# Residual rows copied into the output by eight transfers beside the MLP, routing steps in single instructions, fillers in other places and numbers

## The chip, the cores and the metric

The kernel runs on one core of a Trainium2 chip. The metric is the device time of one execution in microseconds (us); the median of three runs is given. A difference under 0.2% (0.8 us) can't be told from no change here.

## What is computed

A vision tower over 16 images (B = 16) of 38 tokens (S = 38: a class token, the tokenizer's own, 36 patches) and 256 features. It has two layers; each is a mixer and a mixture of experts, and after each the input is added back. What the change touches is the end of the second attention and the last mixture of experts, an expert-choice MLP (shown shortened, per image):

```python
# x: (16, 38, 256) after the second attention; residual in the outer sum
n = layernorm(x)                                     # the MLP's input
p = softmax(n @ choice_w.T)                          # (b, 38, 8): token -> expert
value, index = top_k(p.transpose, 38 * 2 // 8)       # each expert picks 9 tokens of each image
picked = gather(n, index)                            # (b, 8, 9, 256)
y = silu(picked @ w1[e]) @ w2[e]                     # 8 experts, 256 -> 512 -> 256
out = x + scatter_add(y * value, index)              # (16, 38, 256)
```

## The kernel before

Everything is one program per engine, written out by hand in the order in which it runs; engines are tied by semaphores. The features lie on partitions (`h`, 2 chunks of 128 features, 16 x 38 tokens), and most products are matmuls with 304 columns, half of the images. PSUM has eight banks: four (`four`, also called acc) that stages use as they like, and four in a ring. `PSUM_TILES` lists every tile in the order of its filling; `open_tile` takes the next bank of the ring and lets TensorE wait until the tile that was four places ahead in the ring has been read (`dve_evac`, `act_evac` count the reads). Tiles in `IN_ACC` live in `four` and wait for nothing there. `keep_busy(n)` writes n matmuls of constants (128x512, bfloat16) whose result nobody reads.

The stages of the last 80 us, in TensorE's order:

1. The second attention. `scores2` and `weighted2` are made of 32x32 matmuls (L1100, L1111): `weighted2(four, 0, j)` for the first four heads' groups, then a loop of `FILL2` = 14 fillers of 192 columns (L1142), then `weighted2(p, 1, j)` into the ring tiles pv2. Each `weighted2` waits for `prob2t_done`, VectorE's transposes (L2099) behind GpSimd's scaling (L2311). ScalarE and VectorE read pv2 (L1629, L2124), and the output projection L1156 follows, whose second half needs them.
2. Routing. Tokens stand on partitions here, in six groups `GRP` of three images (114 rows, four groups) or two images (76 rows, two groups). TensorE makes `route` (logits and mean, L1180) and `meansq3` (L1188). VectorE and ScalarE then make the softmax and the norm on tiny tiles; each step is two instructions, one for the four groups of 114 rows and one for the two of 76 rows, as in `for r, a, b in both: V.tensor_tensor(...)`. `settle` makes VectorE wait for its own last result.
3. `tokens_of(g2)` (L1197) turns the tokens to rows; ScalarE normalizes them into `x_tok` (L1648). `probs_t` (L1209) turns the probabilities to one row per image and expert. VectorE copies them (`pt`, L2190), finds the nine largest by `max` of 8, `match_replace`, a second `max`, a copy of its first value (L2198) and a second `match_replace`, and ranks them (L2194 to L2202; `rank_done`). TensorE turns values and ranks back (L1218 to L1222, tile `rank_t`), and VectorE compares the ranks with 1 to 9 (`pick`, L2208, two halves, `pick_done`).
4. Gather: 12 matmuls L1234 of `x_tok` with `pick`, read by VectorE (L2219). GpSimd makes `pickw` (L2316), from which TensorE makes `scatter_t` (L1245).
5. MLP: per expert two `hid` tiles (L1259), ScalarE's silu (L1663), one `y` tile (L1270), read by VectorE (L2226). The weights come in loads of 512 KB on SyncE's queue (L648) into six buffers, three experts ahead.
6. `tokens` and `scattered` (L1279, L1288) put the result into `four`, VectorE copies each bank into `res` (L2230) and SyncE stores it.

The residual is added on TensorE: `residual(k)` (L1170), 8 matmuls with the identity, writes x of four images into bank `four[k]`, and `scattered` accumulates on it. The four calls stand in TensorE's order at `residual(0)` behind `tokens_of(1)`, `residual(1)` ahead of `rank_t`, `residual(2)` between `rank_t` and the gather, and `residual(3)` between the gather and `scatter_t`.

Of the kernel before, what the change touches and what calls it, by code (L numbers as in the profile page):

```python
# [33 lines left out]
T = B * S  # L34
# [12 lines left out]
RC = 64  # L47
# [29 lines left out]
def psum_order():  # L77
# [119 lines left out]
    add("act", "x_tok", 1)  # L197
    add("dve", "probs_t")
    add("act", "x_tok", 2)
    add("dve", "rank_t")  # L200
    for g in BY_HALF:
        add("dve", "gather", g)
# [16 lines left out]
IN_ACC.update({("v2", g): g for g in range(3)})  # L219
RING_TILES = [t for t in PSUM_TILES if t[0] not in IN_ACC]  # L220
# [44 lines left out]
FILL2 = 14  # L265
# [7 lines left out]
def build(nc, io):  # L273
    with ExitStack() as ctx:
# [148 lines left out]
        x_tok = y_tok.rearrange("p b n -> p (b n)")[:, 0:6 * D].rearrange("p (g n) -> p g n", g=6)  # L423
        y_t = cut(KC * B * E3 * CAP, "p (k b e c) -> p k b e c", k=KC, b=B, e=E3)
# [4 lines left out]
        top8, next8, ninth = (cut(8) for _ in range(3))  # L429
# [113 lines left out]
        res_done = sem("res_done")  # L543

# [111 lines left out]
        def _(pe):  # L656
# [506 lines left out]
            def residual(k):  # L1163

                for p in range(2):
                    for kc in range(KC):
                        for t in range(2):
                            b = 4 * k + 2 * p + t
                            at = kc * T + b * S
                            mm(four[k][64 * t:64 * t + 64, D * p + 128 * kc:D * p + 128 * kc + 128],  # L1170
                               h_all[:, at:at + 64], ident, start=(p == 0 and kc == 0), stop=True, skip_group_check=True)
# [47 lines left out]
            mm(p[0:GMAX, 128:256], constb("ident")[0:GMAX, 0:GMAX], constb("other_image")[0:GMAX, :],  # L1219
               start=False, stop=True, skip_group_check=True)  # L1220
# [3 lines left out]
            residual(2)  # L1224
            first = open_tile("gather", 0)
            pe.wait_ge(act_evac, evacuated("x_tok", 2))
            for g in BY_HALF:
                t0, r = GRP[g]
                pe.wait_ge(pick_done, t0 // HT + 1)
# [53 lines left out]
            def scattered(b2):  # L1283
                pe.wait_ge(act_evac, evacuated("y_tok", b2))
                k, p = b2 // 2, b2 % 2
                for t in range(2):
                    b = 2 * b2 + t
                    last = mm(four[k][64 * t:64 * t + 64, D * p:D * p + D], scatter_t[0:72, b * S:b * S + 64],  # L1288
                              y_tok[0:72, b, :], start=False, stop=True, skip_group_check=True)
                if p:  # L1290
                    last.then_inc(res_filled, 1)

            pe.wait_ge(act_evac, evacuated("scatter_t", 1))
# [9 lines left out]
        def _(act):  # L1303
# [353 lines left out]
            for e in range(E3):  # L1657
                for f2 in range(2):
# [4 lines left out]
                    A(hid[e % 2][:, n * f2:n * f2 + n], bank("hid", e, f2)[:, 0:n], ACT.Silu).then_inc(act_evac, 1)  # L1663
            for b2 in range(8):
# [7 lines left out]
        def _(dve):  # L1672
# [462 lines left out]
            by_group = lambda p, a, b: p[:, a * RC:b * RC].rearrange("p (g n) -> p g n", n=RC)  # L2135
            p = bank("route")
            for r, a, b in both:
                last = V.tensor_reduce(psum3[0:r, a:b, 0], by_group(p[0:r], a, b)[:, :, 0:E3], AXX, ALU.max)
            settle(last)
            for r, a, b in both:  # L2140
                V.tensor_tensor(pwork[0:r, a:b, :], by_group(p[0:r], a, b)[:, :, 0:E3],
                                psum3[0:r, a:b, :].to_broadcast([r, b - a, E3]), ALU.subtract)
            for r, a, b in both:
                last = V.tensor_copy(mean3[0:r, a:b], by_group(p[0:r], a, b)[:, :, E3])
# [3 lines left out]
            for r, a, b in both:  # L2148
                last = V.tensor_tensor(offset3[0:r, a:b], mean3[0:r, a:b], mean3[0:r, a:b], ALU.mult)
            settle(last)  # L2150
            dve.wait_ge(tiles_filled, filled("meansq3"))
            for r, a, b in both:
                last = V.tensor_tensor(var3[0:r, a:b], by_group(bank("meansq3")[0:r], a, b)[:, :, 0],
                                       offset3[0:r, a:b], ALU.subtract)
# [4 lines left out]
            for r, a, b in both:  # L2159
# [3 lines left out]
            for r, a, b in both:  # L2163
                last = V.scalar_tensor_tensor(offset3[0:r, a:b], mean3[0:r, a:b], -1.0, rstd3[0:r, a:b],
                                              ALU.mult, ALU.mult)
            last.then_inc(offset3_done, 1)
            dve.wait_ge(exp3_done, 1)
            for r, a, b in both:
                last = V.tensor_reduce(psum3[0:r, a:b, 0], pwork[0:r, a:b, :], AXX, ALU.add)
            settle(last)  # L2170
            for r, a, b in both:
                last = V.reciprocal(psum3[0:r, a:b, :], psum3[0:r, a:b, :])
            settle(last)
            for r, a, b in both:
                last = V.tensor_tensor(probs[0:r, a:b, :], pwork[0:r, a:b, :],
                                       psum3[0:r, a:b, :].to_broadcast([r, b - a, E3]), ALU.mult)
            settle(last)
            image_of = const("image_of").rearrange("p (g b) -> p g b", g=6)
            for r, a, b in both:
                n, images_of = b - a, 8 if a == 0 else 4  # L2180
                last = V.tensor_tensor(pspread[0:r, a:b, 0:images_of * E3].rearrange("p g (b e) -> p g b e", e=E3),
                                       probs[0:r, a:b, :].unsqueeze(2).to_broadcast([r, n, images_of, E3]),
                                       image_of[0:r, a:b, 0:images_of].unsqueeze(3).to_broadcast([r, n, images_of, E3]),
                                       ALU.mult)
            last.then_inc(spread_done, 1)
# [3 lines left out]
            p = bank("probs_t")  # L2189
            V.tensor_copy(pt[:, 0:GMAX].rearrange("p (i s) -> p i s", i=3),  # L2190
                          p[:, 0:S].unsqueeze(1).to_broadcast([128, 3, S])).then_inc(dve_evac, 1)
            dve.wait_ge(dve_evac, evacuated("probs_t"))
            p_be = pt[:, 0:S]
# [259 lines left out]
```

## Time and profile before

| | us |
|---|---|
| median of 3 runs | 413.68 (413.22 to 413.84) |
| the profiled execution | 415.8 |
| its span, first to last instruction | 413.5 |
| TensorE matmuls busy | 387.8 (94%) |
| VectorE, ScalarE, GpSimd busy | 281.1, 193.8, 82.5 |

The profiled execution is one run of its own; it takes 2.3 us more than its span. All places below are in us from the start of that span. TensorE is nearly always busy, so a stage is read by what TensorE waits for in it. The mean granted clock of TensorE is 0.991 of full speed.

### The profile page before, as it was taken

The page shows a single profiled execution, that of the slowest core. Times are in us where ns is not written, and L with a number is a line of the kernel's source. Part 1 is how long each engine was busy: PE and PEld are TensorE (multiplying, and loading weights), DVE is VectorE, ACT ScalarE, POOL GpSimd, SP SyncE. Part 2 cuts the span into 40 slices and gives each one's busy share as a digit, 9 for nine tenths or more (in the row PEclk, how much of TensorE's full clock was granted, in tenths as well). Part 3 has the DMA queues.
Part 4 walks back from the last instruction along what each step waited for, and adds up shares of the span by engine and source line. Part 5 has one row for each costly group of instructions (what it writes and reads, how often), then busy time and mean ns, then how long its engine had stood idle before and what let it go on. Part 6 is the DMA issues. An engine that isn't in the chain of part 4 may idle for free.

```text
span 413.5 us, 8856 instructions
## 1 busy us (share of the span) xinstructions
PE 387.8 (94%) x3524; PEld 338.0 (82%) x3524; DVE 281.1 (68%) x572; ACT 193.8 (47%) x449; POOL 82.5 (20%) x57
## 2 busy tenths in 40 slices
PE   8999889999999789999999999998899979899996
PEld 5677788888888458889989999998895867799993
DVE  0496367857797987769984997799598686540112
ACT  1487676446777447761424354135305553422123
POOL 0344054606663512410000002000000040020000
PEclk9999999999999999999999999999899998999999
DMA  8916210100110010694442366265100000006812
GB/s 292 355 45 204 77 52 0 52 2 26 53 52 28 1 51 8 188 287 136 123 118 81 88 188 183 52 188 205 44 2 0 3 3 5 2 2 197 267 46 101
DMA packets 15401, 39.37 MB, mean 95 GB/s; under 512 B 2617, under 2 KB 3769, under 8 KB 15233
## 3 DMA queue, kind: packets, MB, share of 16 engines
q1 hardware_dynamic: 13776, 37.58, 29.0%
q10 hardware_dynamic: 1584, 1.23, 0.9%
q8 instruction: 28, 0.46, 0.5%
q14 instruction: 13, 0.10, 0.1%
HBM read 37.60 MB, written 1.20 MB: 94 GB/s over the span
## 4 chain that ended last, share of the span: by engine, by line
PE 82%; DVE 8%; ACT 4%; issue 3%; POOL 2%; DVEq 0%; ACTq 0%
PE ring L744 11%; PE ring L745 9%; PE ring L746 9%; PE acc L744 5%; PE acc L745 5%; PE acc L746 5%; PE ring L1259 4%; PE ring L1270 4%; PE ring L734 3%; PE ring L873 2%; PE acc L679 2%; PE ring L802 2%; ACT region_x L1443 2%; PE ring L995 1%; POOL w_lo L2257 1%
## 5 line engine op out<-in xcount | busy, mean ns | idle before, releaser
L744 PE MATMUL ring<-hn_hi,w_hi 128*128 128x304 f32 x256 | 82.0, 320 | 2.0 <-POOL w_lo L2257 1.6
L745 PE MATMUL ring<-hn_lo,w_hi 128*128 128x304 f32 x256 | 77.3, 302 | 0.0
L746 PE MATMUL ring<-hn_hi,w_lo 128*128 128x304 f32 x256 | 76.9, 301 | 0.0
L744 PE MATMUL acc<-act_hl,w_hi 128*128 128x304 f32 x160 | 49.9, 312 | 4.2 <-POOL act_hl L2290 2.4
L744 PEld LDWEIGHTS ring<-hn_hi,w_hi 128*128 128x128 f32 x256 | 48.2, 188 | 6.8 <-POOL w_lo L2257 1.9
L745 PE MATMUL acc<-act_hl,w_hi 128*128 128x304 f32 x160 | 48.7, 305 | 0.0
L746 PE MATMUL acc<-act_hl,w_lo 128*128 128x304 f32 x160 | 48.4, 303 | 0.0
L745 PEld LDWEIGHTS ring<-hn_lo,w_hi 128*128 128x128 f32 x256 | 48.1, 188 | 0.0
L746 PEld LDWEIGHTS ring<-hn_hi,w_lo 128*128 128x128 f32 x256 | 48.2, 188 | 0.0
L2257 POOL TENSOR_TENSOR w_lo<-raw,w_hi 128x1024 fp32r<-128x1024 f32 (+1 forms) x16 | 36.6, 2297 | 43.7 <-ACT w_hi L1369 43.6
L1997 DVE TENSOR_TENSOR act_hl<-region_x 128x1216 fp32r<-128x1216 f32 x32 | 44.8, 1418 | 0.3
L744 PEld LDWEIGHTS acc<-act_hl,w_hi 128*128 128x128 f32 x160 | 30.5, 191 | 6.5 <-issue 5.2
L1369 ACT ACTIVATE w_hi<-raw 128x1024 fp32r<-128x1024 f32 (+1 forms) x30 | 29.8, 1006 | 4.9 <-DMA raw<-in_pieces 4.9
L745 PEld LDWEIGHTS acc<-act_hl,w_hi 128*128 128x128 f32 x160 | 30.5, 191 | 0.0
L746 PEld LDWEIGHTS acc<-act_hl,w_lo 128*128 128x128 f32 x160 | 30.5, 191 | 0.0
L1825 DVE SCALAR_TENSOR_TENSOR region_x<-region_x,ring 128x304 f32<-128x304 f32 x32 | 14.8, 470 | 19.6 <-ACT region_x L1410 19.5
L1968 DVE COPY_PREDICATED region_x<-region_x,ring 128x304 f32<-128x304 int32 x56 | 25.0, 493 | 2.6 <-PE ring L746 2.6
L1508 ACT ACTIVATE region_x<-region_x 114x456 f32<-114x456 f32 (+1 forms) x16 | 7.2, 452 | 40.3 <-DVE region_x L1939 40.3
L2226 DVE COPY region_x<-ring 128x288 f32<-128x288 f32 x8 | 3.7, 458 | 30.8 <-PE ring L1270 30.8
L1443 ACT ACTIVATE region_x<-ring,region_x 114x114 f32<-114x114 f32 (+1 forms) x96 | 23.2, 373 | 0.0
L2282 POOL TENSOR_TENSOR region_x<-region_x,minus_half 128x16 f32<-128x16 f32 x6 | 20.5, 3409 | 8.9 <-DVE region_x L1792 8.9
L1521 ACT ACTIVATE region_x<-region_x 114x114 f32<-114x114 f32 (+1 forms) x48 | 14.7, 369 | 14.1 <-DVE region_x L1950 13.9
(309 smaller groups left out, 771.4 us busy)
## 6 DMA issues: line engine op xcount, KB each, us to landing
raw<-in_pieces SPq DMA_DIRECT2D x26, 512.0 KB, 4.0
region_x<-onehot_rows SPq DMA_DIRECT2D x56, 152.0 KB, 4.0
region_x<-in_mlp SPq DMA_DIRECT2D x9, 512.0 KB, 4.6
raw<-in_mlp SPq DMA_DIRECT2D x7, 512.0 KB, 3.9
region_x<-in_patches SPq DMA_DIRECT2D x6, 288.0 KB, 5.4
csb<-in_csb SPq DMA_DIRECT2D x1, 1514.0 KB, 13.6
raw<-in_pieces SPq DMA_DIRECT2D x4, 256.0 KB, 3.1
out<-region_x SPq DMA_DIRECT2D x4, 256.0 KB, 2.0
```

The source lines that it names most:

```text
L744: mm(out, w[0][cols_w], x[0][cols_x], start=start, stop=False)
L745: mm(out, w[0][cols_w], x[1][cols_x], start=False, stop=False)
L746: return mm(out, w[1][cols_w], x[0][cols_x], start=False, stop=stop)
L1259: last = mm(p[:, i * n:(i + 1) * n], w_mlp[m % 6][:, at:at + 128], x_in[:, kc, e], start=(kc == 0), stop=(kc == KC - 1))
L1270: last = mm(p[:, mc * n:(mc + 1) * n], w_mlp[m % 6][:, at:at + 128], hid[(e - 1) % 2][:, f * n:(f + 1) * n], start=(f == 0), stop=(f == 3))
L1369: A(w_hi[:, n % SPLIT, 0:width], raw[:, n % RAW, 0:width], ACT.Copy).then_inc(hi_done, 1)
L1443: last = A(decay[i][0:r, x * r:(x + 1) * r], bank("decay", c, i)[0:r, x * r:(x + 1) * r], ACT.Exp, bias=cum[0:r, gi, hd:hd + 1])
L1825: V.scalar_tensor_tensor(dst[:, hf * HT:(hf + 1) * HT], tanh_qk[i], 1.0, bank(name, c, hf)[:, 0:HT], ALU.add, ALU.mult).then_inc(dve_evac, 1)
L1968: V.copy_predicated(vt[:, half], chosen[j % MASKS][:, half].bitcast(I32), data).then_inc(dve_evac, 1)
L1997: V.tensor_tensor(act_hl[:, :, o:o + T], gout_hl, chosen[i % MASKS].unsqueeze(1).to_broadcast([128, 2, T]), ALU.mult).then_inc(masked, 1)
L2257: G.tensor_tensor(w_lo[:, n % SPLIT, 0:width], raw[:, n % RAW, 0:width], w_hi[:, n % SPLIT, 0:width].bitcast(F32), ALU.subtract).then_inc( ...
L2282: G.tensor_tensor(gstd[l % 2], gvar[l % 2], minus_half[:, :], ALU.pow).then_inc(gstd_done, 1)
```

## The change

- The four `residual` calls go. Instead ScalarE copies the rows that `tokens_of` made, not normalized, into `h_rows` (6 activations behind its x_tok ones), and behind the silus of expert 1 it issues 8 transfers SBUF to SBUF (two images each, 38 partitions x 2 x 256) from `h_rows` into `res`. `scattered` starts fresh sums, and VectorE's last step is `four[k] + res` instead of a copy. Two waits for the transfers (`rows_moved`) stand ahead of the `y_tok` reads on ScalarE and of the last step on VectorE.
- The x_tok tiles move from the ring into `four`; all three `tokens_of` stand together, and `keep_busy(4)` ahead of and `keep_busy(6)` behind `probs_t`.
- Each routing step is one instruction for all six groups. Two small matmuls of constants ahead of L1180 write the rows of `route` and `meansq3` that the groups of 76 rows leave out.
- VectorE's search reads `probs_t` in PSUM; its copy `pt` is made behind the ranks; the ninth value is found by one `tensor_reduce`. The turned values get a tile of their own, `value_t`.
- `FILL2` is 24 instead of 14, and the fillers wait for the first pv2 bank alone.

```diff
-    add("dve", "probs_t")
     add("act", "x_tok", 2)
+    add("dve", "probs_t")
     add("dve", "rank_t")
+    add("dve", "value_t")
...
+IN_ACC.update({("x_tok", g): g for g in range(3)})
...
-FILL2 = 14
+FILL2 = 24
+FILL3 = 6
...
-            p = [open_tile("pv2", qd) for qd in range(4)]
+            p = [open_tile("pv2", 0)]
             for _ in range(FILL2):
                 mm(p[0][:, 320:512], constb("ident"), constb("select")[:, 0:192], start=True, stop=True)
+            p += [open_tile("pv2", qd) for qd in range(1, 4)]
...
             route, meansq = open_tile("route"), open_tile("meansq3")
+            for p in (route, meansq):
+                mm(p[:, 4 * RC:6 * RC], constb("ident"), constb("select")[:, 0:2 * RC], start=True, stop=True)
...
-            tokens_of(0)
-            tokens_of(1)
-            residual(0)
+            for g2 in range(3):
+                tokens_of(g2)
+            keep_busy(4, four[3])
...
-            tokens_of(2)
+            keep_busy(FILL3, four[3])
             p = open_tile("rank_t")
-            residual(1)
-            pe.wait_ge(dve_evac, evacuated("probs_t"))
-            mm(p[0:GMAX, 0:128], pt[:, 0:GMAX], ident, start=True, stop=True)
...
-            residual(2)
+            p = open_tile("value_t")
+            pe.wait_ge(dve_evac, evacuated("probs_t"))
+            mm(p[0:GMAX, 0:128], pt[:, 0:GMAX], ident, start=True, stop=True).then_inc(tiles_filled, 1)
...
-            residual(3)
             pe.wait_ge(pickw_done, 1)
...
-                              y_tok[0:72, b, :], start=False, stop=True, skip_group_check=True)
+                              y_tok[0:72, b, :], start=True, stop=True)
...
-            for r, a, b in ((GMAX, 0, 4), (76, 4, 6)):
-                last = A(pwork[0:r, a:b, :], pwork[0:r, a:b, :], ACT.Exp)
-            last.then_inc(exp3_done, 1)
+            A(pwork[0:GMAX], pwork[0:GMAX], ACT.Exp).then_inc(exp3_done, 1)
...
+            for g in range(6):
+                r = GRP[g][1]
+                A(h_rows[0:r, g, :], bank("x_tok", g // 2)[0:r, D * (g % 2):D * (g % 2) + D],
+                  ACT.Copy).then_inc(rows_copied, 1)
...
+                if e == 1:
+                    act.wait_ge(rows_copied, 6)
+                    for g in (0, 1, 4):
+                        t0, r = GRP[g]
+                        for i in range(r // S):
+                            b = t0 // S + i
+                            t, at = b % 2, D * (b // 2)
+                            out_rows = res.rearrange("p k (q n) -> p (k q) n", q=2)[64 * t:64 * t + S]
+                            step = 2 if g < 2 else 1
+                            nc.scalar.dma_start(out_rows[:, b // 2:b // 2 + 5:4, :],
+                                                h_rows[S * i:S * i + S, g:g + step + 1:step, :]).then_inc(rows_moved, 16)
+            act.wait_ge(rows_moved, 16 * B // 2)
...
-            for r, a, b in both:
-                last = V.tensor_tensor(pwork[0:r, a:b, :], pwork[0:r, a:b, :],
-                                       rstd3[0:r, a:b].unsqueeze(2).to_broadcast([r, b - a, E3]), ALU.mult)
+            last = V.tensor_tensor(pwork[0:GMAX, :, :], pwork[0:GMAX, :, :],
+                                   rstd3[0:GMAX].unsqueeze(2).to_broadcast([GMAX, 6, E3]), ALU.mult)
...
-            settle(V.max(out=next8, in_=rest8))
-            dve.wait_ge(ninth_set, 1)
-            settle(V.tensor_copy(ninth[:, 0:1], next8[:, 0:1]))
+            settle(V.tensor_reduce(ninth[:, 0:1], rest8, AXX, ALU.max))
...
+            V.tensor_copy(pt[:, 0:GMAX].rearrange("p (i s) -> p i s", i=3),
+                          p_be.unsqueeze(1).to_broadcast([128, 3, S])).then_inc(dve_evac, 1)
             dve.wait_ge(tiles_filled, filled("rank_t"))
...
+            dve.wait_ge(rows_moved, 16 * B // 2)
             for k in range(4):
                 dve.wait_ge(res_filled, k + 1)
-                V.tensor_copy(res[:, k, :], four[k][:, :]).then_inc(res_done, 1)
+                V.tensor_tensor(res[:, k, :], four[k][:, :], res[:, k, :], ALU.add).then_inc(res_done, 1)
```

TensorE's order at the fillers, with what each row waits for. Before:

```order
L1111 MATMUL acc<-region_x 32x64 [waits prob2t_done]
L1111 MATMUL acc<-region_x 32x64 x18
L1142 MATMUL ring<-csb 128x192 [waits dve_evac]
L1142 MATMUL ring<-csb 128x192 x13
L1111 MATMUL ring<-region_x 32x64 [waits prob2t_done]
L1111 MATMUL ring<-region_x 32x64 x18
```

And now, where L1149 is the filler and L1118 `weighted2`:

```order
L1118 MATMUL acc<-region_x 32x64 [waits prob2t_done]
L1118 MATMUL acc<-region_x 32x64 x18
L1149 MATMUL ring<-csb 128x192 [waits dve_evac]
L1149 MATMUL ring<-csb 128x192 x23
L1118 MATMUL ring<-region_x 32x64 [waits dve_evac,prob2t_done]
L1118 MATMUL ring<-region_x 32x64 x18
```

The rows ahead of the fillers are the same instructions as before; the fillers are ten more, and the waits for the other three banks moved behind them.

TensorE from the turned tokens to `scatter_t`. Before (L1197 tokens, L1170 `residual`, L1209 `probs_t`, L1218 to L1222 `rank_t`, L1234 gather):

```order
L1197 MATMUL ring<-cst,h 114x128 x8
L1170 MATMUL acc<-cst,h 64x128 x8
L1209 MATMUL ring<-cst,region_x 32x38 x8
L1197 MATMUL ring<-cst,h 76x128 x4
L1170 MATMUL acc<-cst,h 64x128 x8
L1218 MATMUL ring<-cst,region_x 114x128
L1219 MATMUL ring<-csb 114x128
L1222 MATMUL ring<-cst,region_x 114x128
L1170 MATMUL acc<-cst,h 64x128 x8
L1234 MATMUL ring<-region_x 128x216 x4
```

And now (L686 `keep_busy`, L1216 and L1219 `rank_t`, L1223 `value_t`, L1236 gather):

```order
L1197 MATMUL acc<-cst,h 114x128 x8
L1197 MATMUL acc<-cst,h 76x128 x4
L686 MATMUL acc<-csb 128x512 x4
L1209 MATMUL ring<-cst,region_x 32x38 x8
L686 MATMUL acc<-csb 128x512 x6
L1216 MATMUL ring<-csb 114x128
L1219 MATMUL ring<-cst,region_x 114x128
L1223 MATMUL ring<-cst,region_x 114x128
L1236 MATMUL ring<-region_x 128x216 x4
```

Between the ranks (L1219) and the gather stands one matmul, where before there stood the eight of `residual(2)`.

## Rows read from the trace of the kernel before

**Rows 1.** The page: the instruction queue; shares of the chain that ended last.
```profile
q8 instruction: 28, 0.46, 0.5%
...
PE 82%; DVE 8%; ACT 4%; issue 3%; POOL 2%; DVEq 0%; ACTq 0%
```

**Rows 2.** Timeline around the fillers L1142: start, length, engine, line, count, idle before and releaser.
```profile
336.94 1.69 PE L1111 MATMUL acc<-region_x 32*32 32x64 f32 x128 [0.78 <-issue]
336.94 1.53 PEld L1111 LDWEIGHTS acc<-region_x 32*32 32x32 f32 x127 [0.93 <-issue]
337.10 0.82 DVE L2085 TENSOR_TENSOR region_x<-ring,region_x 128x640 f32<-128x640 f32 x1
...
340.62 1.81 DVE L2099 STREAM_TRANSPOSE region_x<-region_x 128x640 f32<-128x640 f32 x3 [0.53 <-POOL region_x L2311]
...
340.91 2.01 PE L1142 MATMUL ring<-csb 128*128 128x192 bf16 x14 [2.28 <-issue]
...
342.85 2.82 PE L1111 MATMUL ring<-region_x 32*32 32x64 f32 x152
...
345.71 1.58 ACT L1629 ACTIVATE region_x<-ring,vec 128x160 f32<-128x160 f32 x4 [5.45 <-PE ring L1111]
```

**Rows 3.** Windows: busy (x count) of PE, PEld, DVE, ACT, POOL; PEclk; DMA share; GB/s.
```profile
338.00:339.00 1.00, 0.63 (x54) 0.47 (x37) 0.90 (x3) 0.98 (x2) 0.00 (x0) 1.00 0.09 16
341.40:344.70 3.30, 3.30 (x105) 2.91 (x107) 2.08 (x7) 0.00 (x0) 0.49 (x1) 0.50 0.03 7
343.00:344.00 1.00, 1.00 (x58) 1.00 (x58) 0.54 (x2) 0.00 (x0) 0.00 (x0) 0.50 0.00 0
```

**Rows 4.** Timeline of the routing: four of its steps on VectorE and ScalarE.
```profile
355.76 0.28 DVE L2160 TENSOR_TENSOR region_x<-region_x 114x32 f32<-114x32 f32 x2 [0.51 <-ACT region_x L1639]
...
356.07 0.34 ACT L1642 ACTIVATE region_x<-region_x 114x32 f32<-114x32 f32 x2 [0.34 <-DVE region_x L2160]
...
358.44 0.28 DVE L2190 COPY region_x<-ring 128x114 f32<-128x114 f32 x1 [0.58 <-PE ring L1209]
...
359.51 0.15 DVE L2198 COPY region_x<-region_x 128x1 f32<-128x1 f32 x1
```

**Rows 5.** VectorE from 355 to 361 us by line and shape: xcount, busy, mean ns.
```profile
L2160 DVE TENSOR_TENSOR region_x<-region_x 114x32 f32<-114x32 f32 x1 | 0.2, 193 | 0.5 <-ACT region_x L1639 0.5
```

**Rows 6.** Timeline from the rank matmul to the gather.
```profile
361.22 1.09 PE L1170 MATMUL acc<-cst,h 128*64 128x128 f32 x16
361.33 1.42 DVE L2208 TENSOR_TENSOR region_x<-ring,cst 114x576 f32<-114x576 f32 x2 [0.57 <-PE ring L1222]
...
362.25 4.18 PE L1234 MATMUL ring<-region_x 114*128 114x216 f32 x24
...
363.10 2.18 POOL L2316 TENSOR_TENSOR region_x<-region_x 114x1152 f32<-114x1152 f32 x1 [21.21 <-DVE region_x L2212]
```

**Rows 7.** Timeline of the MLP: weight loads, a silu of expert 1, two matmul groups.
```profile
371.72 4.72 SPq L648 DMA_DIRECT2D region_x<-in_mlp  x3
...
373.69 0.41 ACT L1663 ACTIVATE region_x<-ring 128x288 f32<-128x288 f32 x1 [0.57 <-PE ring L1259]
...
381.33 2.12 PE L1270 MATMUL ring<-region_x,raw 128*128 128x144 f32 x16
...
383.29 2.12 PE L1259 MATMUL ring<-region_x 128*128 128x144 f32 x16
```

**Rows 8.** ScalarE's queue at the start: six issues of transfers, start and length of all.
```profile
0.73 2.87 ACTq L1311 DMA_DIRECT2D region_x<-in_wlin  x6
```

**Rows 9.** SyncE's issues on line L648: ns least/median/most.
```profile
L648 SPq DMA_DIRECT2D region_x<-in_mlp x9: 328/432/1145, 275.2 to 387.8; - x9
```

**Rows 10.** A five-microsecond window of the MLP, columns as in Rows 3.
```profile
375.00:380.00 5.00, 5.00 (x43) 5.00 (x43) 0.89 (x2) 0.82 (x2) 0.00 (x0) 1.00 0.65 206
```

**Rows 11.** The page: issues of weight loads, KB each, us from issue to landing.
```profile
region_x<-in_mlp SPq DMA_DIRECT2D x9, 512.0 KB, 4.6
```

**Rows 12.** Timeline: the last evacuation of the output on VectorE.
```profile
410.36 0.69 DVE L2230 COPY region_x<-acc 128x512 f32<-128x512 f32 x1 [0.17 <-PE acc L1288]
```

More of the change, by code:

```diff
@@ L197, in psum_order @@
     add("act", "x_tok", 1)
+    add("act", "x_tok", 2)
     add("dve", "probs_t")
-    add("act", "x_tok", 2)
     add("dve", "rank_t")
+    add("dve", "value_t")
     for g in BY_HALF:
@@ L428, in build @@
         res = pick_space.rearrange("p (k n) -> p k n", k=4)
-        top8, next8, ninth = (cut(8) for _ in range(3))
+        top8, ninth = (cut(8) for _ in range(2))
+        cut(8)
         rest8, rest9, taken, slot = (cut(S) for _ in range(4))
@@ L543, in build @@
         res_done = sem("res_done")
+        rows_copied = sem("rows_copied")
+        rows_moved = sem("rows_moved")
         def filled(*name):
@@ L1228, in _ @@
                 t0, r = GRP[g]
-                pe.wait_ge(pick_done, t0 // HT + 1)
+                if t0 < HT:
+                    pe.wait_ge(pick_done, 1)
+                else:
+                    pe.wait_ge(dve_evac, evacuated("rank_t"))
                 p = open_tile("gather", g) if g else first
@@ L2147, in _ @@
             dve.wait_ge(ninth_set, 1)
-            for r, a, b in both:
-                last = V.tensor_tensor(offset3[0:r, a:b], mean3[0:r, a:b], mean3[0:r, a:b], ALU.mult)
+            last = V.tensor_tensor(offset3[0:GMAX], mean3[0:GMAX], mean3[0:GMAX], ALU.mult)
             settle(last)
             dve.wait_ge(tiles_filled, filled("meansq3"))
-            for r, a, b in both:
-                last = V.tensor_tensor(var3[0:r, a:b], by_group(bank("meansq3")[0:r], a, b)[:, :, 0],
-                                       offset3[0:r, a:b], ALU.subtract)
+            last = V.tensor_tensor(var3[0:GMAX], by_group(bank("meansq3"))[:, :, 0],
+                                   offset3[0:GMAX], ALU.subtract)
             last.then_inc(dve_evac, 1)
@@ L2166, in _ @@
             last.then_inc(offset3_done, 1)
             dve.wait_ge(exp3_done, 1)
-            for r, a, b in both:
-                last = V.tensor_reduce(psum3[0:r, a:b, 0], pwork[0:r, a:b, :], AXX, ALU.add)
+            last = V.tensor_reduce(psum3[0:GMAX, :, 0], pwork[0:GMAX, :, :], AXX, ALU.add)
             settle(last)
-            for r, a, b in both:
-                last = V.reciprocal(psum3[0:r, a:b, :], psum3[0:r, a:b, :])
+            last = V.reciprocal(psum3[0:GMAX, :, :], psum3[0:GMAX, :, :])
@@ L2173, in _ @@
             settle(last)
-            for r, a, b in both:
-                last = V.tensor_tensor(probs[0:r, a:b, :], pwork[0:r, a:b, :],
-                                       psum3[0:r, a:b, :].to_broadcast([r, b - a, E3]), ALU.mult)
+            last = V.tensor_tensor(probs[0:GMAX, :, :], pwork[0:GMAX, :, :],
+                                   psum3[0:GMAX, :, :].to_broadcast([GMAX, 6, E3]), ALU.mult)
             settle(last)
             image_of = const("image_of").rearrange("p (g b) -> p g b", g=6)
[L2179 to L2184, printed above, removed]
@@ L2185, in _ @@
-            last.then_inc(spread_done, 1)
-            dve.wait_ge(tiles_filled, filled("probs_t"))
[L2189 to L2193, printed above, removed]
+            V.tensor_tensor(pspread[0:GMAX].rearrange("p g (b e) -> p g b e", e=E3),
+                            probs[0:GMAX].unsqueeze(2).to_broadcast([GMAX, 6, 8, E3]),
+                            image_of[0:GMAX].unsqueeze(3).to_broadcast([GMAX, 6, 8, E3]),
+                            ALU.mult).then_inc(spread_done, 1)
@@ L2210, in _ @@
                                        const("iota")[0:GMAX, :].unsqueeze(1).to_broadcast([GMAX, 64, CAP]), ALU.is_equal)
-                last.then_inc(pick_done, 1)
-            V.tensor_copy(ptt[0:GMAX, 0:128], bank("rank_t")[0:GMAX, 0:128]).then_inc(dve_evac, 1)
+                last.then_inc(*((dve_evac, 1) if hf else (pick_done, 1)))
+            dve.wait_ge(tiles_filled, filled("value_t"))
+            V.tensor_copy(ptt[0:GMAX, 0:128], bank("value_t")[0:GMAX, 0:128]).then_inc(dve_evac, 1)
             for g in BY_HALF:
@@ L2312, in _ @@
                                 ALU.mult).then_inc(prob2_scaled, 1)
-            pool.wait_ge(pick_done, 2)
-            pool.wait_ge(dve_evac, evacuated("rank_t"))
+            pool.wait_ge(dve_evac, evacuated("value_t"))
             G.tensor_tensor(pickw[0:GMAX, :].rearrange("p (a c) -> p a c", c=CAP),
```

31 lines of the change are left out of this document (11 added, 20 removed).

## The prediction

> **What bounds the kernel now.** I read the chain that ended last first: TensorE holds 82% of it [rows 1], so a microsecond taken off VectorE counts only where TensorE waits for it. Then I read the timeline from 334 us on, where all edits lie, with three questions: where does TensorE wait, for whom, and at which clock.
>
> At the fillers the reader is to see a wait that no engine explains. TensorE ends the first `weighted2` at 338.63 and its first filler L1142 starts at 340.91, 2.28 us later, put down to "issue" [rows 2]. The last read of a ring bank that the fillers wait for, L2085, ended at 337.92 [rows 2]. So it is not the wait that the change loosens. What was late are the instructions themselves. The burst before it, between the stall of 0.78 us at 336.94 and this one, is 128 matmuls and 127 weight loads, 255 instructions in 1.69 us [rows 2]. The instruction queue moves 28 packets, 0.46 MB, so 16.4 KB each [rows 1], and one such piece (16 GB/s for 1 us) moves in 338 to 339, inside the stall [rows 3]. I read it so: TensorE runs out of a piece of about 256 instructions, and the next enters about 3.9 us after the one before it, 336.94 to 340.88. 32x32 matmuls burn a piece in 1.7 us.
>
> Then the clock: it falls behind this idle stretch, and is 0.50, 1.2 GHz, through 341.4 to 344.7 [rows 3]; 338 to 339 is still at 1.00, 2.4 GHz. The second `weighted2` starts behind the fillers at 342.85, though its transposes ended at 342.43, and ends at 345.67; ScalarE's L1629 starts at 345.71 and everything behind it hangs on that [rows 2].
>
> From there the path is TensorE, except for the small steps of the routing, which hand over one to the other.
>
> **What is removed in the routing.** Each pair of instructions takes 0.28 us (L2160) where its larger one takes 0.193 alone [rows 4, 5]. One instruction for 48 instead of 32 elements adds 16 elements, some 0.02 us by VectorE's 640 elements in 0.82 us [rows 2]. So a pair saves 0.06 to 0.07. On the path stand five such pairs of VectorE (L2153, 2160, 2169, 2172, 2175) and one of ScalarE (0.34 us, L1642 [rows 4], to about 0.25): together 0.4. The sixth of VectorE, `pspread`, now makes 384 elements where it made 320, and I count no gain. The pairs ahead of `meansq3` are hidden by its matmuls.
>
> The copy `pt` in front of the search, 0.28 and its hand-over, goes: 0.31. It runs now behind the ranks, under the wait of 0.57 for the rank matmul [rows 6], and if that cover were gone it would cost 0.28. The second `max` becomes a reduction of equal length; the copy L2198 of 0.15 and its hand-over go: 0.19 [rows 4]. Reading PSUM instead of SBUF I take at nothing; by the copy of 114 values in 0.28 from PSUM it can't be above 0.05 an instruction, 0.1 for two. Sum 0.5.
>
> `residual(2)` is 1.09 us from 361.22, and the gather starts behind it at 362.25 [rows 6]. The gather also needs the first half of `pick`, L2208 x2 from 361.33, 1.42 for both, so half is ready at 362.09. That stall is next: only 0.1 is gained. The `value_t` matmul, one of 0.47 like its sibling, fits in ahead of it, as do the fillers: 4 of 512 columns, 0.9 us, lie in the 1.4 us in which TensorE waited ahead of L1209, 6 in the 2 us behind it. `residual(3)`, 1.02 us per start to start like the one here, stands on the path whole, since TensorE goes from gather to `scatter_t` without a wait if GpSimd is done: L2316 ends at 365.28, and `scatter_t` would start at about 366.4 [rows 6]. GpSimd moves 0.85 sooner with the search, TensorE 1.0, so it stays covered by 1 us. Without that cover the gain would be 1.0 smaller. `residual(0)` and `residual(1)` ran under waits and give nothing.
>
> Sum of the routing: 0.4 + 0.5 + 0.1 + 1.0 = 2.0 us gained.
>
> **What is added.** Fillers: ten more. That the bank wait is looser moves them nowhere, since their piece of instructions arrives when it did; the program ahead of them is the same, and only two waiting instructions fewer stand before the edge. So they start at 340.9 again. 14 take 1.94 us (340.91 to 342.85) [rows 2], the first at full clock, the rest at half, where 192 columns take 0.16. Ten more at half clock: 1.6, so `weighted2` starts at 344.45. It gets 0.5 back, because more of it runs at full clock: 128 matmuls take 1.69 us there, 13 ns each, while 343 to 344 sees only 58, 17 ns each [rows 2, 3]. Until the clock is back at about 344.8 some 20 of 152 pass, 132 at 13 ns are 1.75, and with the tail of 0.2 it ends at about 346.75 against 345.67: **1.1 us lost**, on the path, through L1629. The bounds: if the clock does not fall, 24 fillers take 1.9 us, `weighted2` runs at 13 ns, but its last 48 matmuls lie in the next piece, which can't be there before 344.8; it ends at 345.6, no loss. If it falls as soon as they start, 1.25. I take 1.1, since the trace shows the fall behind exactly this idle stretch, which stays.
>
> The Trainium skill ("Runtime: NRT & Kernel Launch", Instruction fetch mechanics) has the instructions come in 16 KiB blocks and calls the cost of crossing one "mostly hidden". The packet of 16.4 KB agrees; the stall of 2.28 us does not, at this rate of small matmuls. By the page the fillers would start at once, which is the first rival.
>
> Transfers: ScalarE's issues took 2.87 us for 6, 0.48 each [rows 8], so 8 take 3.8. They start behind the last silu of expert 1, at 373.69 + 0.41 = 374.1, and end at 377.9; both silus of expert 2 follow, 0.41 each, by 378.8, and `y` of expert 2 wants them at 381.33 [rows 7]. Hidden by 2.5 us. They move 0.62 MB. 375 to 380 moves 206 GB/s at a share of 0.65 [rows 10], so 317 at full share, and 0.62 MB need 2.0 us, of which 35% of 5 us = 1.75 are free there. The load issued at 376.01 (third of the three that end at 376.44) lands 4.6 later, 380.6, and is wanted at 383.29 [rows 7, 11]: slack 2.7, hidden too. ScalarE's six copies, 0.45 each, run while it has nothing else to do. VectorE's last step is 0.69 for 512 elements as a copy [rows 12]; an addition of 640 from PSUM took 0.82 [rows 2], the same rate: nothing. The two small matmuls ahead of L1180 run in a wait.
>
> **Sum:** -2.0 + 1.1 = -0.9 us; the profiled execution would go from 415.8 to 414.9. It lies 2.1 above the median of the runs, and where those 2.1 are it doesn't show; I take the difference over to the median: 413.7 - 0.9 = **412.8**.
>
> **Rivals.**
> - *The fillers do fill the gap.* They start at 338.6, the clock stays up, and `weighted2` ends 0.5 behind its last transpose: 342.43 + 0.5, 2.7 sooner. With the routing -4.7: 409.0. For it: three of the four waits ahead of them go. Against it: the data were ready at 337.92. 0.06.
> - *The clock doesn't fall, or at another moment*, in most runs: the fillers cost 0 to 0.6. 411.7 to 412.3. One trace can't exclude it; the idle stretch is short. 0.26.
> - *The routing gives only residual(3)*, since another wait (ScalarE's x_tok, GpSimd) takes the place of VectorE's: -1.0 + 1.1, 413.8, no change. 0.09.
> - *Slower: the issues hold the silu.* One issue on SyncE took 1.145 us [rows 9]. At that each, 8 take 9.2, the silus end at 384.1 and `y` of expert 2 waits 2.8: 415.6. It decides from 0.8 an issue on ((381.33 - 0.82 - 374.1) / 8). Against it: 0.48 on this queue. 0.05.
> - *Slower: the clock falls in the routing too.* Matmuls gave way there to 10 fillers and idle time; a stretch at half clock like the one above costs up to half of its 3.4 us, 1.7: 414.5. For it: 0.6 us of the wait ahead of L1209 stay, and 0.4 to 0.5 each ahead of `rank_t` and the gather, close together. 0.08.
>
> **The numbers.** The forecast has 0.46, with its own range 412.4 to 413.2. 411.4 to 413.9 holds it, the second and the third rival, 0.81. Under 0.2%, 0.83 us, a run can't tell a change; 412.85 lies at the edge of the forecast, so half of it counts as faster: 0.23 + 0.26 + 0.06 = 0.55 faster, 0.09 slower, the rest no change.
>
> **What would show it.** The first filler at 340.9 behind "issue" again, the clock at 0.5 from 341.4 to 344.8, L1629 at 346.8; L1209 at its place + 0.7; gather, `scatter_t` without a gap; MLP's first matmul at 369.5 - 0.9 = 368.6; eight issues of under 0.6 us, and no idle time of TensorE in the MLP. A first filler before 340, or TensorE waiting at L1270 of expert 2, would make the prediction wrong.

## The result: slower, 424.98 us against 413.84

| | before | after |
|---|---|---|
| median (5 runs each) | 413.84 (413.22 to 414.48) | 424.98 (423.09 to 426.14) |
| ratio, 95% interval | | 1.0261 (1.0226 to 1.0296) |
| span of the profiled execution | 413.5 | 423.5 |
| granted clock, mean over the span | 0.991 | 0.983 |

In later comparisons the kernel before spread from 411.95 to 417.36 in single runs, so the intervals of the ratios below, not the 0.2% of the prediction, say what can be told.

The reader is to look first for TensorE's longest wait. The MLP in the timeline after (start, length, engine, line, what; idle before it and who ended it), which answers to [rows 7]; L1260, L1271, L1667 and L1677 are hid, `y`, silu and the issues of the row transfers:

```profile
371.69 2.12 PE L1271 MATMUL ring<-region_x 128*128 128x144 f32 x16
...
371.90 15.63 ACTq L1677 DMA_DIRECT2D region_x<-region_x  x8
...
377.57 1.14 PE L1260 MATMUL ring<-region_x 128*128 128x144 f32 x8
...
387.64 1.01 ACT L1667 ACTIVATE region_x<-ring 128x288 f32<-128x288 f32 x3 [15.34 <-issue]
...
388.10 2.29 PE L1260 MATMUL ring<-region_x 128*128 128x144 f32 x8 [9.39 <-ACT region_x L1667]
...
390.18 3.20 PE L1271 MATMUL ring<-region_x,raw 128*128 128x144 f32 x16
...
411.58 1.50 PE L1280 MATMUL ring<-cst,region_x 128*72 128x128 f32 x12 [0.55 <-DVE region_x L2226]
```

Eight issues hold ScalarE for 15.63 us, from 371.90 to 387.53. The silu of expert 2 comes behind them, and TensorE waits 9.39 us for it, from 378.71 to 388.10, in the middle of expert 3's hid: there the next tile wants the bank of expert 2's first hid. The chain of waits, in order of time, shows the issues one by one (all but the fourth, 0.64 us at 374.09):

```profile
372.30 0.40 ACTq L1677
...
372.73 0.65 ACTq L1677
...
373.41 0.65 ACTq L1677
...
374.76 0.85 ACTq L1677
...
375.64 7.73 ACTq L1677
...
383.40 1.72 ACTq L1677
...
385.15 2.38 ACTq L1677
```

The first five take 0.64 to 0.85 us (the first, cut by the chain, 0.80), the sixth 7.73, then 1.72 and 2.38. I read it as a queue that is full after five of these transfers and takes the next when enough of the older ones has moved. That the transfers are slow themselves shows in a stretch in which nothing else moves, 386 to 393 (packets, MB, mean GB/s; then the queue with packets, MB and its share of the 16 DMA engines):

```profile
DMA packets 306, 0.31 MB, mean 44 GB/s; under 512 B 8, under 2 KB 306, under 8 KB 306
...
q10 hardware_dynamic: 306, 0.31, 13.4%
```

306 packets in 7 us are 44 a us, and the queue keeps 13.4% of 16 engines busy, which is 2.1 engines. The weight loads had slowed them before: from 375.64 to 383.37, beside the loads, the same queue moved 139 packets, 18 a us.

Then the clock. Windows with the busy times of PE, PEld, DVE, ACT, POOL, granted clock, DMA share and GB/s:

```profile
340.00:343.00 3.00, 1.74 (x107) 1.44 (x106) 1.80 (x6) 0.00 (x0) 0.20 (x1) 1.00 0.03 8
344.80:348.10 3.30, 3.30 (x8) 2.23 (x7) 1.45 (x4) 2.46 (x5) 0.00 (x0) 0.51 0.00 0
382.50:392.40 9.90, 4.30 (x18) 4.30 (x19) 0.00 (x0) 1.43 (x4) 0.00 (x0) 0.50 0.13 46
```

The last row is the clock in the long wait: TensorE had stood since 378.71, the granted clock is 0.64 in 382.0 to 382.5, and then it is at half (1.2 GHz) to 392.4, 4.3 us into the work behind the wait. At it, eight hid matmuls take 2.29 us where the eight before the wait took 1.14, and `y` 3.20 instead of 2.12. From the MLP's first matmul to the first L1280 it is 43.9 us, against 32.2 before: 11.7 more, of which 9.4 are the wait and 2.2 the clock.

The other places, TensorE alone, which answer to [rows 2, 6]:

```profile
334.80 1.36 PE L1118 MATMUL acc<-region_x 32*32 32x64 f32 x95
338.19 2.14 PE L1149 MATMUL ring<-csb 128*128 128x192 bf16 x24 [2.04 <-issue]
340.26 1.49 PE L1118 MATMUL ring<-region_x 32*32 32x64 f32 x103
343.55 0.80 PE L1118 MATMUL ring<-region_x 32*32 32x64 f32 x49 [1.80 <-issue]
344.27 6.05 PE L1164 MATMUL acc<-region_x,small_w 128*128 128x304 f32 x16
...
350.36 2.49 PE L1180 MATMUL ring<-small_w,h 128*114 128x64 f32 x24
...
357.92 0.37 PE L1209 MATMUL ring<-cst,region_x 114*32 114x38 f32 x16 [0.75 <-DVE region_x L2185]
...
360.55 0.41 PE L1223 MATMUL ring<-cst,region_x 128*114 128x128 f32 x2
361.66 4.15 PE L1236 MATMUL ring<-region_x 114*128 114x216 f32 x24 [0.69 <-DVE region_x L2207]
365.64 2.21 PE L1246 MATMUL ring<-cst,region_x 114*72 114x38 f32 x32
367.69 4.17 PE L1260 MATMUL ring<-region_x 128*128 128x144 f32 x32
```

The first filler again starts 2.04 us late and is put down to "issue"; a second stall of 1.80 us stands 49 matmuls ahead of the end of the second `weighted2`. From L1180 to the MLP's first matmul it is 17.33 us, against 19.40 before (350.08 to 369.48): 2.07 gained.

Put together, from the end of the first `weighted2` on (338.63 before, 336.15 after):

| stretch | before | after | difference |
|---|---|---|---|
| end of the first `weighted2` to the output projection | 6.97 | 8.12 | +1.15 |
| output projection to L1180 | 4.48 | 6.09 | +1.61 |
| L1180 to the MLP's first matmul | 19.40 | 17.33 | -2.07 |
| MLP to the first `tokens` | 32.16 | 43.89 | +11.73 |
| from there to the end of the span | 11.86 | 11.92 | +0.06 |

That is 12.5 us, while the spans differ by 10.0. The other 2.5 lie ahead of the change, in code that is the same, and say nothing on it: 1.54 of them are one stretch at half clock, at 290.0 to 293.5, which this execution of the kernel before has and that of the kernel after has not. The same 154 matmuls, before and after:

```profile
279.36:302.45 23.09, 20.78 (x154) 19.64 (x153) 18.30 (x29) 9.37 (x20) 0.00 (x0) 0.93 0.30 108
```

```profile
279.40:300.95 21.55, 19.23 (x154) 18.14 (x153) 18.32 (x29) 9.38 (x20) 0.00 (x0) 1.00 0.32 114
```

The +1.61 in the output projection is such a stretch too (344.8 to 348.1), which other executions of this routing lack: in e1's profile the projection takes 4.46 us. Without it, 11.7 + 1.15 - 2.07 = 10.8 us, and the medians differ by 11.1.

The routing steps on VectorE by shape, mean ns behind the busy time, which answer to [rows 4, 5]:

```profile
L2185 DVE TENSOR_TENSOR region_x<-region_x,cst 114x384 f32<-114x384 f32 x1 | 0.6, 559 | 0.0
...
L2170 DVE TENSOR_TENSOR region_x<-region_x 114x48 f32<-114x48 f32 x1 | 0.2, 207 | 0.5 <-ACT region_x L1641 0.5
L2193 DVE MAX8 region_x<-ring 128x8 f32<-128x38 f32 x1 | 0.2, 205 | 0.6 <-PE ring L1209 0.6
...
L2194 DVE MATCH_REPLACE8 region_x<-region_x,ring 128x38 f32<-128x38 f32 x1 | 0.2, 188 | 0.0
```

### The profile page after: what moved, and what is told of

Its sections match the earlier page's. It is cut to its first block, busy times and chain, and to the rows that moved or that the text cites. A ratio compares the mean times of both kernels' runs of the same rounds, so it can differ in the third digit from the quotient of the medians.

```text
span 423.5 us, 8769 instructions
## 1 busy us (share of the span) xinstructions
PE 387.2 (91%) x3476; PEld 337.0 (80%) x3482; DVE 280.8 (66%) x560; ACT 195.1 (46%) x454; POOL 82.4 (19%) x57
## 4 chain that ended last, share of the span: by engine, by line
PE 74%; DVE 11%; ACT 4%; ACTq 4%; issue 3%; POOL 2%; DMA 1%; DVEq 0%
PE ring L751 11%; PE ring L752 9%; PE ring L753 9%; PE acc L751 5%; PE acc L752 5%; PE acc L753 5%; ACTq L1677 4%; PE ring L1260 3%; PE ring L1271 3%; PE ring L741 3%; PE ring L880 2%; PE ring L809 2%; ACT region_x L1445 2%; PE acc L1164 1%; PE ring L1002 1%
## 5 line engine op out<-in xcount | busy, mean ns | idle before, releaser
L751 PE MATMUL acc<-act_hl,w_hi 128*128 128x304 f32 x160 | 49.3, 308 | 4.2 <-POOL act_hl L2291 2.4
L752 PE MATMUL acc<-act_hl,w_hi 128*128 128x304 f32 x160 | 48.3, 302 | 0.0
L2258 POOL TENSOR_TENSOR w_lo<-raw,w_hi 128x1024 fp32r<-128x1024 f32 (+1 forms) x16 | 36.6, 2294 | 43.9 <-ACT w_hi L1371 43.8
L1260 PE MATMUL ring<-region_x 128*128 128x144 f32 x96 | 14.0, 301 | 9.4 <-ACT region_x L1667 9.4
```

The costliest lines, as they stand in the source:

```text
L751: mm(out, w[0][cols_w], x[0][cols_x], start=start, stop=False)
L752: mm(out, w[0][cols_w], x[1][cols_x], start=False, stop=False)
L1260: last = mm(p[:, i * n:(i + 1) * n], w_mlp[m % 6][:, at:at + 128], x_in[:, kc, e], start=(kc == 0), stop=(kc == KC - 1))
L2258: G.tensor_tensor(w_lo[:, n % SPLIT, 0:width], raw[:, n % RAW, 0:width], w_hi[:, n % SPLIT, 0:width].bitcast(F32), ALU.subtract).then_inc( ...
```

## Experiments

Eleven kernels, each timed beside the kernel before on the same chip. Ratios are to that kernel, with a 95% interval. The last has a single run.

**e1_no_transfers.** The addition, the copies and the routing stay.

```diff
-                if e == 1:
-                    ... (8 issues)
-            act.wait_ge(rows_moved, 16 * B // 2)
-            dve.wait_ge(rows_moved, 16 * B // 2)
```

> The changed kernel without its 8 transfers and without the two waits for them (the residual is left out of the output; the rows are still copied and an addition of what stands in the buffer still made). Theory: the whole loss comes from the issues that hold ScalarE, 9.4 us of waiting at L1260 and about 2.2 us of matmuls at half clock behind it. Then this runs in 424.98 - 11.6, about 413.4, and no later than that by a better clock, 411.8 to 414. Rival (the loss lies in the fillers and the routing): it stays above 418.

Measured: 412.82 us, ratio 0.998 (0.9954 to 1.0005). The loss goes with the transfers; the rest of the change together makes no difference that can be told.

**e2_rows36 and e3_rows37.** Only the number of partitions differs.

```diff
-                            out_rows = res.rearrange("p k (q n) -> p (k q) n", q=2)[64 * t:64 * t + S]
+                            out_rows = res.rearrange("p k (q n) -> p (k q) n", q=2)[64 * t:64 * t + 36]
...
-                                                h_rows[S * i:S * i + S, g:g + step + 1:step, :]).then_inc(rows_moved, 16)
+                                                h_rows[S * i:S * i + 36, g:g + step + 1:step, :]).then_inc(rows_moved, 16)
```

(37 in the other.)

> As the changed kernel, but each of the 8 transfers moves 36 of the 38 rows of its images (the residual of the last two positions is left out). Theory (a transfer is spread over the largest number up to 16 that divides its count of partitions; 38 gives 2 engines, 36 gives 12): 1 KB packets move at 12 x 21 = some 250 a us instead of 44, the issues take about 0.65 us each, 5.2 in all, the silu of expert 2 is ready by 380, and TensorE does not wait: 412 to 414. Rival A (bytes or packets as such): 5% fewer packets, 21 instead of 22 us, still slower by about 10 us, 424. Rival B (the weight loads alongside slow them): 424 too.

> As the changed kernel, but each transfer moves 37 of the 38 rows (the residual of the last position is left out). Theory: 37 is prime, so one engine serves a transfer, 21 packets a us alone and 5 beside the weight loads; the sixth issue waits longer still, and the time grows to 430 to 445. Rivals A and B: 424, like the changed kernel.

Measured: 36 partitions 413.41 us, 0.9982 (0.9964 to 1.0); 37 partitions 435.65, 1.0507 (1.0483 to 1.0531). One more partition costs 22 us. ScalarE's queue on the pages (packets, MB, share), of the kernel after, with 38:

```profile
q10 hardware_dynamic: 2208, 1.85, 1.4%
```

with 36:

```profile
q10 hardware_dynamic: 2256, 1.82, 1.4%
```

and with 37:

```profile
q10 hardware_dynamic: 2184, 1.84, 1.3%
```

The kernel before has 1584 on this queue. 38 partitions add 624, which is 608 of data (8 x 38 x 2) and 16 more, 2 a transfer. 36 add 672: 576 and 96, 12 a transfer. 37 add 600: 592 and 8, 1 a transfer. I read the small ones as one closing packet per engine, so the number of engines is in the packet count. The share of the engines says the same for 37: where the queue runs alone, 395 to 399, it moves 86 packets, 22 a us, and keeps 1.07 of 16 engines busy:

```profile
q10 hardware_dynamic: 86, 0.09, 6.7%
```

The issues on the line (count: least/median/most ns), with 36:

```profile
L1677 ACTq DMA_DIRECT2D region_x<-region_x x8: 789/790/962, 371.1 to 377.1; - x8
```

and with 37, with TensorE's wait for the silu in the grouped view (busy, mean ns, idle before and for whom):

```profile
L1677 ACTq DMA_DIRECT2D region_x<-region_x x8: 647/3713/6966, 371.5 to 395.1; - x8
```

```profile
L1260 PE MATMUL ring<-region_x 128*128 128x144 f32 x80 | 11.8, 304 | 21.0 <-ACT region_x L1667 21.0
```

With 37 it is the third issue that stands first, not the sixth:

```profile
373.04 4.06 ACTq L1677
```

So what fills the queue is not a number of transfers. One with 37 partitions puts 74 data packets on one engine, one with 38 puts 38 on each of two; what exactly is counted is not shown. With 36 none takes above 0.96, but eight take 6.7, so TensorE still waits 0.47 for the silu:

```profile
378.41 1.25 PE L1260 MATMUL ring<-region_x 128*128 128x144 f32 x8 [0.47 <-ACT region_x L1667]
```

The rivals of bytes and of the weight loads as the whole cause fall: both had the two kernels alike.

**e4_early.** The issues move ahead of all MLP loads, the buffer `res` to a free place.

```diff
+            act.wait_ge(rows_copied, 6)
+            act.wait_ge(dve_evac, evacuated("rank_t"))
+            ... (the 8 issues)
             A(scatter_t[0:72, T:T + PAD], h_all[0:72, KC * T:], ACT.Copy)
...
-                if e == 1:
-                    ...
```

> The changed kernel with all 8 transfers issued directly behind ScalarE's row copies (about 362 us, behind the ranks), before the MLP's weight loads run, into another buffer. Whole computation. Two engines without contention take 608 packets at 44 a us, 13.8 us; if some 5 transfers fit in the queue, the eighth issue returns about 5 us behind the start, 367 to 369, near the time at which ScalarE is wanted again (368). Theory of two engines plus contention: 412.5 to 415. If contention plays no part and the queue holds fewer, ScalarE is held until about 374 and it takes 418 or more.

Measured: 418.61 us, 1.0097 (1.0079 to 1.0114), outside the first range and inside that of the other case, 418 or more, whose condition did not hold: the queue again took five. Issues and the wait of TensorE:

```profile
362.16 10.71 ACTq L1665 DMA_DIRECT2D region_x<-region_x  x8
...
373.59 4.18 PE L1260 MATMUL ring<-region_x 128*128 128x144 f32 x16 [3.80 <-ACT region_x L1671]
```

With almost no loads beside them eight issues take 10.7 instead of 15.6 us. So of the 15.6 some 4.9 go with the loads and, against the 6.7 of e2, 4.0 with the two engines; the 6.7 are eight issues that nothing blocks. My figure of 5 us in all had too fast a queue: the last three issues take 2.67, 1.79 and 2.48 us, while the queue moves 87, 81 and 98 packets, and one transfer has 78.

**e5_spread.** The whole computation with a shape that spreads.

```diff
-                if e == 1:
+                if 1 <= e <= 4:
                     act.wait_ge(rows_copied, 6)
-                    for g in (0, 1, 4):
...
+                    for g, i in PAIRS[2 * e - 2:2 * e]:
...
+                        for r0, r1 in ((0, 36), (36, S)):
+                            nc.scalar.dma_start(out_rows[64 * (b % 2) + r0:64 * (b % 2) + r1, b // 2:b // 2 + 5:4, :],
+                                                h_rows[S * i + r0:S * i + r1, g:g + step + 1:step, :]).then_inc(rows_moved, 16)
```

> The whole computation, with the rows moved by 16 transfers: rows 0 to 35 of a pair of images in one (12 engines), rows 36 and 37 in another (2 engines, 4 packets), and four issues behind each of experts 1 to 4 instead of eight behind expert 1. Issues of 0.65 to 0.8 us, 2.6 to 3.2 us per expert against 2.53 us that ScalarE is free there and some 2.5 us of slack. Theory of the engines: TensorE never waits in the MLP, as without transfers, 412.8 (411.8 to 414). If the 2-row transfers block the queue as the 38-row ones did, TensorE waits several us again, above 416.

Measured: 412.76 us, 0.9969 (0.9948 to 0.999), and TensorE has no wait in the MLP. Its page has 2304 packets on this queue, 720 more than the kernel before: 608 of data, 8 x 12 for the transfers of 36 rows and 8 x 2 for those of 2, so one closing packet per engine fits here too. Twice as many transfers, issued in pieces:

```profile
L1676 ACTq DMA_DIRECT2D region_x<-region_x x16: 662/762/963, 371.0 to 385.2; - x16
```

**e6_pe_residual and e7_pe_residual_14.** No transfers: TensorE adds the residual, at other places than before.

```diff
-            keep_busy(4, four[3])
+            residual(3)
...
-            keep_busy(FILL3, four[3])
+            pe.wait_ge(act_evac, evacuated("x_tok", 1))
+            residual(0)
+            residual(1)
...
             pe.wait_ge(act_evac, evacuated("x_tok", 2))
+            residual(2)
```

and in the second also FILL2 = 14 with the four waits ahead of them.

> The whole computation, with the changed routing and the changed fillers, but the residual added by TensorE as before: residual(3) in place of the 4 fillers, residual(0) and (1) in place of the 6 fillers, residual(2) behind the turned values; no row copies and no transfers. From the trace of the changed kernel TensorE waits 0.69 us ahead of the gather, and residual(2) takes 1.02, so it costs 0.35 against no_transfers: 0.35 above that one, 413.1, and about 1.0 under the kernel before if the fillers cost nothing on the mean, or equal to it if they cost 1.1 us.

> As pe_residual, with the fillers as before the change (14, behind all four bank waits). If ten more fillers cost 1.1 us in most runs, as I predicted, this is 0.8 to 1.1 us faster than pe_residual; if the late instructions bound this place whatever the fillers do, it is within 0.3 us of it. 412 to 413.

Measured on one chip: 413.41 us, 0.9991 (0.997 to 1.0012), and 412.08, 0.9949 (0.9924 to 0.9973). Ten more fillers and their order cost 1.3 us between the two; the single runs scatter so much (412.6 to 415.6 and 410.8 to 415.3) that this is known to about 1 us either way.

**e8_before_fill24.** The other way round: the kernel before with this edit alone (the diff of FILL2 and `open_tile` above).

> The kernel before with the edit of the fillers alone: 24, waiting for the first bank alone. My prediction: they start behind the same stall for instructions, 2 us or more behind the first weighted values, and cost 0 to 1.2 us: 413.9 to 415.3. Rival (they fill the gap and keep the clock up): they start at once and it is 2 to 2.7 us faster, 411.5.

Measured: 414.89 us, 1.002 (0.9994 to 1.0046). Taken alone the interval holds 1, so it shows no cost by itself; it points the same way as e6 against e7. The first filler stays late:

```profile
335.15 1.69 PE L1111 MATMUL acc<-region_x 32*32 32x64 f32 x128 [0.76 <-issue]
339.15 3.37 PE L1142 MATMUL ring<-csb 128*128 128x192 bf16 x24 [2.31 <-issue]
342.46 2.41 PE L1111 MATMUL ring<-region_x 32*32 32x64 f32 x152
344.80 4.44 PE L1157 MATMUL acc<-region_x,small_w 128*128 128x304 f32 x16
```

From the end of the first `weighted2` to the output projection it is 336.84 to 344.80, 7.96 us, against 6.97 in the kernel before (338.63 to 345.60).

**e9_spread_14 and e10_spread_2.** The spread transfers with 14 fillers behind the four waits as before, and with 2.

```diff
-            p = [open_tile("pv2", 0)]
+            p = [open_tile("pv2", qd) for qd in range(4)]
...
-            p += [open_tile("pv2", qd) for qd in range(1, 4)]
...
-FILL2 = 24
+FILL2 = 14
```

> The whole computation: the spread transfers and the changed routing with the fillers of before (14, behind all four waits). If the fillers cost 1.0 to 1.3 us, as before_fill24 and the pair with TensorE's residual showed, this is the fastest kernel, 0.8 to 1.3 us under spread: 411.6, 0.994 of the kernel before.

> The same with 2 fillers instead of 14. Theory: the second weighted values wait for transposes and then for late instructions, not for fillers, so 12 fillers fewer (1.0 us at full, 1.9 at half clock) give 0 to 0.8 us; less activity may cost the clock in more runs, which takes back as much: 410.8 to 412.2. If fillers kept the clock up, it is slower than spread_14 by 0.5 or more.

Measured: **411.19 us, 0.9928 (0.9899 to 0.9957)**, and 411.37, 0.9942 (0.9921 to 0.9963). The first has the lowest median of all, 2.5 us under the one before on its chip. Its interval overlaps those of e10 and of e7, which has the same fillers and routing steps and leaves the residual on TensorE; so these runs do not show that moving the residual by transfers gains anything over that. Twelve fillers fewer give nothing. With 2 of them TensorE waits first for instructions and then for VectorE's transposes (L2113):

```profile
339.35 0.33 PE L1150 MATMUL ring<-csb 128*128 128x192 bf16 x2 [2.26 <-issue]
340.57 3.54 PE L1119 MATMUL ring<-region_x 32*32 32x64 f32 x152 [0.89 <-DVE region_x L2113]
```

**e11_before_shift.** `keep_busy(18)` behind `norm(2)` becomes `keep_busy(28)`.

> The kernel before with 10 more fillers of 512 columns far ahead, behind norm(2) (28 for 18), one look. Theory of late instructions: a piece of 256 instructions now ends 20 instructions sooner in the program, so the stall in front of the first filler L1142 moves into the first weighted values L1111, some 10 matmuls ahead of their end, and L1142 follows without a stall. Rival (the fillers wait for a bank or for data): the stall stays in front of L1142. The time, some 2 us above before, says nothing.

Measured: 413.64 us, one run, which says nothing on the time. The stall has moved, by the 10 matmuls that were forecast:

```profile
339.05 0.38 PE L1111 MATMUL acc<-region_x 32*32 32x64 f32 x10 [1.76 <-issue]
339.36 1.33 PE L1142 MATMUL ring<-csb 128*128 128x192 bf16 x14
340.62 1.49 PE L1111 MATMUL ring<-region_x 32*32 32x64 f32 x103
342.71 0.80 PE L1111 MATMUL ring<-region_x 32*32 32x64 f32 x49 [0.60 <-issue]
```

L1142 follows without idle time. A wait for a bank or for data would have stayed in front of it. So the stall belongs to a place in the stream of instructions, which is what late instructions make; it rests on this one execution.

## Why the prediction was wrong

- **The step that failed is the price of the transfers:** "ScalarE's issues took 2.87 us for 6, 0.48 each [rows 8], so 8 take 3.8", "Hidden by 2.5 us". They take 15.6, and TensorE waits 9.39 for what stands behind them. Even where nothing blocks (e2) they take 6.7, 0.84 each. The row was of transfers with 128 partitions; these have 38, and I costed their bytes at the share of all 16 engines ("0.62 MB need 2.0 us") and never asked over how many engines one of them is spread. By the packets it is 2, e3 has 1 and e2 has 12. The estimate could have been made from [rows 10]: 317 GB/s at full share are 19.8 for one of 16 engines, so 0.62 MB over two need some 16 us. Measured without other traffic, 608 packets at 44 a us are 14 us.
- The Trainium skill has this rule ("DMA: Bandwidth & Descriptors", Why a DMA increments its semaphore by 16 and not by 1): a transfer uses the largest number up to 16 that divides the slowest dimension of both sides. By it 38 give 2, 37 give 1 and 36 give 12; the packet counts agree in all three. I did not look for it where I priced a shape that the trace lacked.
- **The rival of the issues that hold the silu** was the case; I had given it 0.05. Its mechanism, ScalarE's order and the threshold of 0.8 us an issue stand: at 0.84 each (e2, 6.7 us for 8) TensorE waits 0.47 us, so without a wait it would be 0.78. Its price was 1.145 an issue from one row; the mean was 1.95, and the wait began at the bank of the second hid, earlier than the `y` from which I counted. It left the clock out, 2.2 us. So its time, 415.6, was 9.4 short.
- **The routing** was right in its terms: 2.07 us measured, 2.0 said. To L1209 it gave 0.36 (0.4 said; pairs at 0.193 became 0.207), from L1209 to the gather 0.51 (0.6), from the gather to `scatter_t` 1.15 (1.0). `pspread` takes 0.56 and gives nothing, as said; a search from PSUM costs 0.004 to 0.005 more an instruction (`max` 205 against 201 ns, `match_replace` 188 against 183).
- **The fillers** were near in size, in part by luck: 1.1 said, 1.0 (e8) and 1.3 (e6 to e7) measured, neither of them sharp. They start late for want of instructions in each of these traces, as said. In e8's trace the rest goes as I had it: the 24 fillers run at half clock, 3.37 us. In the trace after it does not. The clock stays up there (1.00 in 340 to 343), they take 2.14, and by my bound that meant no loss; but the loss is the same, 1.15, because the next piece of instructions came at 343.55, 5.4 us behind the one before it, where I had said 3.9. With 14 fillers it came after 3.7 (e9, e11: 339.05 to 342.71). From the end of the first `weighted2` to the output projection e9, with the clock up as well, takes 6.31 us (335.46 to 341.77) against the 8.12 of the kernel after: at full clock the ten fillers cost 1.8 there, where my bound had nothing. What makes it later with 24 is open.
- -2.1 and +1.1 would have made 412.8. e1, which has all but the transfers, is 412.82, but with before at 414.15 on its chip: 1.3 us gained where I had 0.9, and its interval holds no change at all. That the two figures agree to the digit is chance.

## What to carry to other kernels

Price a transfer by its shape: work out how many engines its number of partitions lets it use, then its packets by the rate of so many engines, before asking what hides it. Each issue in a compute engine's own queue is work of that engine, and it lasts as long as the transfers ahead of it when the queue is full; ask what stands behind the last issue and when that is wanted. Where an engine stalls on "issue" behind a burst of tiny instructions, count the instructions; here neither a looser wait nor more fillers helped.

## What the hardware showed that I had not expected

- 36 partitions against 37: 413.4 against 435.7 us for 3% more bytes.
- ScalarE's queue took five transfers of 38 partitions and then blocked; the sixth issue took 7.73 us beside the weight loads. Of 37 partitions it took two, of 36 all eight.
- An issue of a transfer between buffers in SBUF takes 0.64 to 0.96 us even when the queue is free (0.79 median with 36 partitions), against 0.48 for the loads of [rows 8].
- The stretches at half clock lie at other places in each execution. The profiled one of the kernel before has two, 290.0 to 293.5 and 341.4 to 344.7; that of the kernel after has one at 344.8 to 348.1, in `L1164`, which then takes 6.05 instead of 4.45 us, and the one of the long wait; that of e9 has none. The prediction read only from 334 us on and took the 2.1 us by which the profiled execution lies above the median as unexplained; the first stretch, 1.54 us, lies ahead of that.
- Part of the spread of single runs of the kernel before goes with it. Of the 35 timed beside e5 to e8, the four with a mean granted clock of 0.988 or less took 415.24 to 417.36 us, the ten with 0.998 or more 412.07 to 414.25. Why the clock falls in one execution and not in another is not shown.
